# Two chunks transposed by TensorE instead of DMA at the turn from the recurrent layer to the feed-forward layer, with new orders of loads, norms and squares around it

## The diff under test

The normed tiles of chunks 1 and 2 of the second half are transposed by TensorE between its value products, and copied out of PSUM by ScalarE (tiles 0 and 2) and VectorE (tiles 1 and 3); chunks 3 and up keep the DMA transpose. Chunk 2's x is loaded after q of chunk 2; SyncE's order around it follows. The second half of the value weights is loaded in two parts. The squares for chunk 0's norm of the second half go from ScalarE to VectorE. In the first half chunk 1's convolution uses banks 0 to 7 in order, the copies out of it are split evenly between ScalarE and VectorE, and four scans of chunk 0 stand between the norms of chunk 1. The lists of ScalarE, VectorE and GpSimd for chunks 1 to 3 of the second half are reordered, and chunk 3 is written out ahead of the loop.

```diff
 def conv_bank(c, t):
-            return (t + 4) % 8 if c <= 1 else t % 4
+            if c == 0:
+                return (t + 4) % 8
+            return t if c == 1 else t % 4
+        def n3_bank(c, s):
+            return s if c == 1 else (6 + s) % 8
...
 sync_program
             on.wait_ge("sqrt", 2 * NCH)
             for s in range(SUB):
                 load_X(1, s)
-            on.wait_ge("hs", 8 * NCH)
-            for s in range(SUB):
-                load_X(2, s)
             store_o(LAST, 0)
             store_o(LAST, 1)
             load_q(2, 0)
             store_o(LAST, 2)
             load_q(2, 1)
             store_o(LAST, 3)
-            for s in range(SUB):
-                transpose_t3(1, s)
             load_q(2, 2)
             load_q(2, 3)
+            on.wait_ge("hs", 8 * NCH)
+            for s in range(SUB):
+                load_X(2, s)
             for s in range(SUB):
                 load_q(3, s)
+            for s in range(SUB):
+                store_y(0, s)
+                load_X(3, s)
+            for s in range(SUB):
+                load_q(4, s)
+            for s in range(SUB):
+                transpose_t3(3, s)
...
 gpsimd_program
+                    on.wait_ge("hs", 8 * LAST + 4)
+                    weight(fvb[:, 0:2 * D], "fv", "w_fvb", 4 * D, 6 * D)
                     q_scale(1)
                     on.wait_ge("hs", 8 * NCH)
-                    weight(fvb, "fv", "w_fvb", 4 * D, 8 * D)
+                    weight(fvb[:, 2 * D:4 * D], "fv", "w_fvb", 6 * D, 8 * D)
...
 tensor_program
                 if c == 0:
+                    conv(1, 0)
                     on.wait_ge("sgi", 8)
-                    conv(1, 0)
                     conv(1, 1)
...
+            def features_n3(c, s, j):
+                on.wait_ge("n3", SUB * c + s + 1)
+                if c == 1:
+                    on.wait_ge("oe", SUB * LAST + 2 + s // 2 + 1)
+                else:
+                    on.wait_ge("sgf", SUB + (2 if j < 4 else 3))
+                to_features(n3, s, n3_bank(c, s))
...
+                if c == 1:
+                    features_n3(2, 0, 2)
+                    features_n3(2, 1, 3)
...
+                    if c == 0 and s in (2, 3):
+                        on.wait_ge("lnx", 3 * SUB + (s - 1))
+                        on.wait_ge("lnv", s - 1)
+                    if c == 1 and s == 1:
+                        on.wait_ge("lnx", 3 * SUB + 3)
+                        on.wait_ge("lnv", 3)
+                    if c == 1 and s == 2:
+                        on.wait_ge("lnx", 3 * SUB + 4)
+                        on.wait_ge("lnv", 4)
                     token_pair(ka, fv, "pv", s, ff_bank(2 * s))
+                    if c == 0 and s in (0, 1):
+                        features_n3(1, 2 * s, 4 + 2 * s)
+                        features_n3(1, 2 * s + 1, 5 + 2 * s)
+                    if c == 1 and s == 0:
+                        features_n3(2, 2, 4)
+                        features_n3(2, 3, 5)
...
 scalar_program (chunk 1's part of the new order)
             evict_o(LAST, 3)
+            feature_major(3, 0)
             square_o(2, 0)
             square_o(2, 1)
             square_v(0, 0)
+            feature_major(3, 2)
+            square_q(2, 0)
             square_o(2, 2)
-            square_q(2, 0)
-            square_o(2, 3)
             square_q(2, 1)
             norm4(0, 0)
+            square_o(2, 3)
...
 vector_program
+            def square_x2v(s):
+                on.wait_ge("x2", s + 1)
+                on.wait_ge("tr1%d" % s, 16 * (LAST - 1))
+                v.scalar_tensor_tensor(ln1[:, s, :], xin[:, s, :], 1.0 / D, xin[:, s, :], ALU.mult, ALU.mult,
+                                       accum_out=sx2[:, s:s + 1]).then_inc(S["sx0"], 1)
+            def feature_major_v(c, s):
+                on.wait_ge("pt", SUB * (c + 2) + s + 1)
+                on.wait_ge("fh", c)
+                v.tensor_copy(fF[:, :, HALO + s * 128:HALO + (s + 1) * 128],
+                              tbank(n3_bank(c, s)).rearrange("p (m t) -> p m t", m=KC)
+                              ).then_inc(S["lnv"], 1)
...
-            for s in range(SUB):
-                ln1_stats(1, s)
-                if s % 2 == 1:
-                    ln1_norm(1, s - 1)
-                    ln1_norm(1, s)
+            ln1_stats(1, 0)
+            ln1_stats(1, 1)
+            scan_r(0, 0)
+            ln1_norm(1, 0)
+            ln1_norm(1, 1)
+            ln1_stats(1, 2)
+            scan_r(0, 1)
+            ln1_stats(1, 3)
+            scan_r(0, 2)
+            ln1_norm(1, 2)
+            ln1_norm(1, 3)
+            scan_r(0, 3)
...
             square_k(0, 0)
             square_k(0, 1)
+            evict_v(0, 0)
+            feature_major_v(1, 1)
             mul_q(2, 0)
             mul_q(2, 1)
+            feature_major_v(1, 3)
             shift_diff(1)
-            evict_v(0, 0)
             mix_k(1)
```

More of the change, by code:

```diff
@@ L43 @@
     "pt", "pc", "pr", "pi", "po", "pk", "pf", "pv",
-    "lnx", "sgr", "sgi", "xc", "es", "eg", "sqrt", "hb", "oe", "sqo", "sqq",
+    "lnx", "lnv", "sx0", "sgr", "sgi", "xc", "es", "eg", "sqrt", "hb", "oe", "sqo", "sqq",
     "sx", "n3", "rl", "sgf", "sv", "n4",
@@ L182, in n_xc @@
             if c == 1:
-                return 4 + (t + 1 if t < 4 else 5 + (t - 4) // 2)
-            return 10 + 8 * (c - 2) + t + 1
+                return 4 + t // 2 + 1
+            return 8 + 8 * (c - 2) + t + 1
         def by_act(c, s):
@@ L296, in sync_program @@
             store_o(LAST, 3)
-            for s in range(SUB):
-                transpose_t3(1, s)
             load_q(2, 2)
             load_q(2, 3)
+            on.wait_ge("hs", 8 * NCH)
+            for s in range(SUB):
+                load_X(2, s)
             for s in range(SUB):
                 load_q(3, s)
-            for c in range(1, NCH):
+            for s in range(SUB):
[5 more added lines that the diff above has]
+                transpose_t3(3, s)
+            for c in range(2, NCH):
                 for s in range(SUB):
@@ L307, in sync_program @@
                         load_X(c + 2, s)
-                if c == 1:
+                if c + 3 < NCH:
                     for s in range(SUB):
-                        transpose_t3(2, s)
+                        load_q(c + 3, s)
+                if c + 2 < NCH:
                     for s in range(SUB):
-                        load_q(4, s)
-                if c == 2:
-                    for s in range(SUB):
[L315 to L322, removed]
+                        transpose_t3(c + 2, s)
             for s in range(SUB):
@@ L390, in ln3_rstd @@
                 ts(tmp[:, 2, i:n], tmp[:, 1, i:n], -1.0, LN_EPS)
-                on.wait_ge("sx", n)
+                if c == 0:
+                    on.wait_ge("sx0", n)
+                else:
+                    on.wait_ge("sx", n - SUB)
                 tt(tmp[:, 3, i:n], tmp[:, 2, i:n], sx2[:, i:n], ALU.add)
@@ L468, in gpsimd_program @@
             q_scale(3)
-            for s in range(1, SUB):
-                ln4_rstd(1, s)
+            ln4_rstd(1, 1)
             ln3_rstd(3)
+            ln4_rstd(1, 2)
+            ln4_rstd(1, 3)
             q_scale(4)
             ln4_rstd(2, 0)
+            ln4_rstd(2, 1)
             ln3_rstd(4)
-            ln4_rstd(2, 1)
-            for c in range(3, NCH):
+            ln4_rstd(2, 2)
+            ln4_rstd(2, 3)
+            q_scale(5)
+            ln4_rstd(3, 0)
+            ln3_rstd(5)
+            ln4_rstd(3, 1)
+            for c in range(4, NCH):
                 ln4_rstd(c - 1, 2)
@@ L495, in feature_group, with to_features @@
                 mm.then_inc(S[sem], 1)
-            def to_features(src, s):
+            def to_features(src, s, b=None):
+                b = s if b is None else b
                 for m in range(KC):
-                    mm = pe.transpose(tbank(s)[:, m * 128:(m + 1) * 128], src[:, s, m * 128:(m + 1) * 128],
+                    mm = pe.transpose(tbank(b)[:, m * 128:(m + 1) * 128], src[:, s, m * 128:(m + 1) * 128],
                                       ident[:, :])
@@ L556, in tensor_program @@
                 if c <= 1:
-                    on.wait_ge("xcv", 4 + 2 * c)
+                    on.wait_ge("xcv", 4 + 4 * c)
                 on.wait_ge("xc", n_xc(c, KC - 1))
@@ L632, in tensor_program @@
                         token_pair(hb, ow, "po", s, out_bank(LAST, s), 8 * LAST)
+                if c == 1:
+                    features_n3(2, 0, 2)
+                    features_n3(2, 1, 3)
                 on.wait_ge("w_fva", 16)
-                on.wait_ge("w_fvb", 16)
+                on.wait_ge("w_fvb", 32)
                 on.wait_ge("ka", 2 * (c + 1))
@@ L673, in feature_major @@
                     on.wait_ge("hl1", 1)
+                if j >= 3:
+                    on.wait_ge("fh", j - 2)
+                b = n3_bank(j - 2, s) if j >= 3 else s
                 a.activation(ln1F[:, :, HALO + s * 128:HALO + (s + 1) * 128],
```

(166 more changed lines are left out.)

## The program it belongs to

```python
# layer 1, per sequence; every _layernorm has no weights
x1 = _layernorm(x)
x_conv = causal_depthwise_conv(x1, taps=4) + bias
r_t = sigmoid(x_conv @ Wr.T + br);  i_t = sigmoid(x_conv @ Wi.T + bi)
a_t = sigmoid(log_a) ** (8 * r_t)
b_t = sqrt(clip(1 - a_t * a_t, 1e-6)) * (i_t * x_conv)
log_A = clip(cumsum(log(a_t)), -80);  A = exp(log_A)
h = A * cumsum(b_t * exp(-log_A))
x = x + _layernorm(_rmsnorm(h @ out_w.T, norm_w))
# layer 2
n = _layernorm(x);  n_prev = n shifted by one token
xr = mu_r * n + (1 - mu_r) * n_prev;  xk = mu_k * n + (1 - mu_k) * n_prev
out = sigmoid(xr @ W_r.T) * (square(relu(xk @ W_k.T)) @ W_v.T)
y = x + _layernorm(out)
```

## Where the time went without the edit

| | before |
|---|---|
| time, median of 3 runs (lowest to highest) | 789.79 us (789.27 to 791.95) |
| the profiled execution's own time, and its span | 790.55 us, 789.0 us |
| spans of the 8 cores | 782.0 to 789.0 us |
| TensorE busy (matmul) | 716.1 us, 91% |
| VectorE, ScalarE, GpSimd busy | 596.7, 586.8, 208.5 us |
| TensorE busy, 420 to 460 us | 27.36 of 40 us |
| TensorE busy, 480 to 520 us | 29.15 of 40 us |
| TensorE busy, 540 to 580 us | 28.60 of 40 us |

### Profiler output for the unedited kernel

The page is one execution under the profiler, slowest core; times in us unless marked ns, Lnnn a source line. Parts: engine busy times, 40 slices in busy tenths (PEclk is TensorE's granted clock), DMA queues, the critical chain, the costliest instruction groups (busy, mean ns, idle before and its releaser), DMA issues.

```text
span 789.0 us, 13114 instructions; the slowest of 8 cores (782.0 to 789.0 us)
## 1 busy us (share of the span) xinstructions
PE 716.1 (91%) x4232; PEld 323.3 (41%) x4232; DVE 596.7 (76%) x806; ACT 586.8 (74%) x717; POOL 208.5 (26%) x406
## 2 busy tenths in 40 slices
PE   6888999999999999989997598698779999999993
PEld 3443444444444444435443243243234444444441
DVE  5589999989999999959982773875869696955414
ACT  3459888898998989899875468276696969682524
POOL 3003020110303015020021361560642436250304
PEclk9999999999999999999999899899799999999998
DMA  8990727472361626289559639076374555340202
GB/s 193 223 203 26 188 108 197 151 149 94 88 160 75 160 107 143 99 193 163 151 148 229 157 107 247 21 237 137 108 213 159 162 176 181 125 135 27 106 1 107
DMA packets 80180, 111.52 MB, mean 141 GB/s; under 512 B 57840, under 2 KB 57840, under 8 KB 79472
## 3 DMA queue, kind: packets, MB, share of 16 engines
q1 hardware_dynamic: 78240, 98.10, 42.3%
q0 software_dynamic: 1872, 12.58, 9.8%
HBM read 76.06 MB, written 33.55 MB: 139 GB/s over the span
## 4 chain that ended last, share of the span: by engine, by line
PE 55%; ACT 11%; DVE 10%; issue 10%; POOL 5%; SPq 4%; DMA 4%; DVEq 0%; POOLq 0%; ACTq 0%
PE PS L524 28%; PE PS L493 24%; SPq L233 4%; ACT junk L655 3%; DVE gb L1117 3%; PE PS L511 2%; POOL tmp L338 2%; ACT gb L713 2%; DMA y<-qt 1%; DMA ln1F<-ln 1%; DVE ln L1150 1%; DVE qt L1129 1%; ACT tb L690 1%; DMA xin<-x 1%; ACT dq L723 1%
## 5 line engine op out<-in xcount | busy, mean ns | idle before, releaser
L493 PE MATMUL PS<-xc,w_a 128*128 128x512 bf16 x1024 | 233.7, 390 | 27.9 <-DVE xc L1159 15.4
L493 PEld LDWEIGHTS PS<-xc,w_a 128*128 128x128 bf16 x1024 | 101.8, 100 | 157.5 <-issue 44.3
L493 PE MATMUL PS<-xc,w_b 128*128 128x512 bf16 x512 | 114.1, 383 | 5.3 <-ACT r L683 5.3
L524 PE MATMUL PS<-w_c,hb 128*128 128x512 bf16 x512 | 113.2, 379 | 1.0 <-DVE hb L1117 0.8
L1079 DVE TENSOR_TENSOR_SCAN ub<-r,ub,c 128x512 f32<-128x512 bf16 x64 | 82.2, 1284 | 7.9 <-DVE r L1073 2.1
L655 ACT ACTIVATE junk<-qt 128x1024 bf16<-128x1024 f32 x64 | 67.1, 1054 | 19.7 <-DVE qt L1129 12.5
L493 PEld LDWEIGHTS PS<-xc,w_b 128*128 128x128 bf16 x512 | 50.1, 98 | 66.6 <-issue 8.5
L524 PE MATMUL PS<-fvd,dq 128*128 128x512 bf16 x256 | 66.5, 383 | 10.2 <-ACT w_c L792 4.6
L524 PEld LDWEIGHTS PS<-w_c,hb 128*128 128x128 bf16 x512 | 49.1, 98 | 61.5 <-issue 4.6
L354 POOL TENSOR_SCALAR tmp<-mv 128x2 f32<-128x2 f32 x16 | 10.8, 677 | 235.8 <-DVE mv L1049 235.8
L1129 DVE SCALAR_TENSOR_TENSOR qt<-qt,nw 128x1024 f32<-128x1024 f32 x32 | 38.1, 1220 | 40.1 <-ACT junk L655 39.8
(11 more groups left out here) (117 smaller groups left out, 1102.7 us busy)
## 6 DMA issues: line engine op xcount, KB each, us to landing
y<-ob SPq DMA_DIRECT2D x60, 512.0 KB, 3.1
xin<-x SPq DMA_DIRECT2D x44, 512.0 KB, 6.3
qt<-y SPq DMA_DIRECT2D x32, 512.0 KB, 6.0
ub<-x SPq DMA_DIRECT2D x12, 512.0 KB, 7.4
gb<-x SPq DMA_DIRECT2D x8, 512.0 KB, 4.4
w_a<-wr POOLq DMA_DIRECT2D x4, 512.0 KB, 10.8
w_b<-wi POOLq DMA_DIRECT2D x4, 512.0 KB, 21.2
w_c<-ow POOLq DMA_DIRECT2D x1, 2048.0 KB, 20.2
```

What stands on the lines that cost most here:

```text
L493: mm = pe.matmul(bank(m if b is None else b), w[:, (m * KC + k) * 128:(m * KC + k + 1) * 128], act[:, k, :], start=(k == 0), stop=(k == KC ...
L524: mm = pe.matmul(bank(b + half), act[:, k, s * 128:(s + 1) * 128], rhs(k, half * 512), start=(k == 0), stop=(k == KC - 1))
```

## Measured

New time over old: 0.985, so faster.

The changed kernel takes 778.19 us (777.8 to 779.19, four executions) against 790.18 us: a ratio of 0.985 (95% interval 0.9832 to 0.9869), 11.9 us of the 790.2. The profiled execution took 777.8 us, its slowest core's span is 776.3 us; TensorE is busy 712.1 us of it, VectorE 604.9, ScalarE 583.9. The kernel before had four executions, 789.27 to 791.95 us.

The account below looks back on a forecast made before the run. It targeted TensorE's waits, 38.7 us between 400 and 600 us, most where chunks 1 and 2 begin. 11 + 4 + 7 + 2 + 2.5 - 4.6, about 22 us off 789.8, gave 768 us, 755 to 780 in 8 of 10.

Parts of the forecast that it names:

- Transposes on TensorE: Start of chunks 1 and 2, second half: 11 of 15.4 us mixed-tile wait back, for 4.6 us added TensorE work.
- The loads of q that were to come 10 us earlier: Loads for chunks 2 and 3: issued some 10 us earlier without transposes in the DMA queue, so statistics run ahead.
- Weights in two parts: Value weights' second half, first part loaded before the last scans: 4 of the 4.6 us wait come back.
- Waits in chunks 2 to 4 for the output tile and the squared key: Second half: with loads issued earlier, 7 us back of waits of 7.0 and 5.4 us.
- for the gate: Second half: 2 us back of TensorE's waits on the gate, as statistics run ahead.
- The start: First half, chunk 1's convolved tile: other banks and earlier scans return 2.5 of the 3.0 us wait.

## Looking back

### Why the prediction was right in direction and wrong in its terms

The main cause of the gain is not the one that I named. Moving the loads of chunk 2's x behind q (the raw product with `out_w`, which goes to DRAM and comes back), loading the second half of the value weights in two parts and squaring chunk 0 on VectorE, without the transposes on TensorE and the new orders of chunks 1 to 3, gave a ratio of 0.9891 (0.9871 to 0.991), 8.6 of the 11.9 us that the whole change gave. With the transposes alone given back to the DMA queue, the median span of the changed kernel's cores rose by only 1.9 us, from 774.05 to 775.9. The turn into the feed-forward layer, from TensorE's last product with `out_w` to chunk 1's key product, was held up by traffic: beside 2 MB of x that nobody needed yet the stores of q took 8.9 us to land and the weights 15.0 on the slowest core. The stores and loads of q behind them came late and in a bunch, and the four DMA transposes were issued into that bunch. With the loads moved and no other help for the transposes the stores landed in 3.5 us, and on one and the same core the transposes were issued from 428.35 over 5.5 us in place of from 430.56 over 8.8. The turn took 39.8 to 43.4 us on the eight cores before, 36.9 to 37.7 with these moves alone, 35.8 and 35.9 on two cores with all but the transposes on TensorE, and 33.1 to 35.1 with everything.

The prediction was 768 us in a range of 755 to 780, with faster at 0.91; 778.2 us lies in the range, near its upper end, and the gain is 12 where the sum said 22. That it lies there is partly luck: the move of x and of the squares, which gave much of the 12, had no price in the sum. By its terms:

- Transposes on TensorE, 11 us back of the 15.4 us wait for the mixed tile (the key product's input, in chunks 1 and 2), at a price of 4.6. The wait did shrink to 3.8, and the price is right (1.06 us for two calls, 4.3 for eight). But the step took the slow issue of the DMA transposes for a property of theirs, and it was the queue's: with them back on it the changed kernel lost 1.9 us, not the 6.4 that the two figures leave. The loads of q that were to come 10 us earlier by the transposes' leaving came 8.3 us earlier with the transposes still there (419.45 in place of 427.73 us on the same core), once the loads of x were moved.
- Weights in two parts, 4 us. The wait of 4.6 us went, but with the weights in one load again it came back on three of eight cores only, with 1.0 to 1.3 us, and the kernel lost about 1.5 us, within its uncertainty: the moved loads of x had made most of the room for the weights. Nor do these 4 us add to the 11: after the value products TensorE still stood 6.1 to 10.2 us for the mixed tile, so by these rows starting them sooner alone would have made that wait longer. On six of the eight cores the first products behind the wait for the weights had also run at the lower level of TensorE's clock, 0.43 us each against 0.22; that is gone too, and lay ahead of the same wait.
- Waits in chunks 2 to 4 for the output tile and the squared key, 7 us, and for the gate, 2. This is the step that failed most. They came to 7.0 and 5.4 us before; after, they and a new wait for VectorE's squares of the keys (0.9 before) come to 4.3, 5.2 and 5.2; the waits for the gate went from 4.6 to 3.2. With chunk 2's half of the transposes' gain and price (5.5 + 7 + 2 - 2.3), about 12 of the sum's 22 us belonged between chunk 1's key product and chunk 5's; this stretch took 200.0 us before and 198.2 after in the median of the cores. Two of these waits, taken away by mending VectorE's order, came back as 4.3 us at the gate product and 2.3 and 2.5 us at the next key product, and the cores' median span fell by 0.75 us: there VectorE's additions to x wait for GpSimd's scale of chunk 3 (3.1 us), and the mix for the gate behind them waits with them.
- The start, 2.5 us. No gain of it is seen: with the start as it was the changed kernel's cores had the same median span, 774.05 us. The copy of the convolved tile held TensorE 2.65 us by VectorE where it had been 3.0 by ScalarE, and the sigmoids 2.9 where it had been 1.7.
- Not in the sum: the squares of chunk 0's norm. ScalarE's four squares, 4.3 us, delayed a sigmoid in the last recurrent chunk, and TensorE waited 3.6 us for it; with the squares on VectorE the wait is gone, and putting them back cost 2.45 us in the cores' median span.

The 8.6 us of loads and squares and the 1.9 us for the transposes leave some 1.4 us for the new orders of the lists, the start and what the parts share; the orders were not undone alone, so their own part stays open. So does what each load is worth by itself: each undone alone in the changed kernel cost 1.2 to 1.5 us with overlapping intervals, less than the two together seem to bring (8.6 less the 2.45 of the squares), which may be because no DMA transposes stand in the queue there any more, or because either of them alone clears most of it; neither was moved alone in the kernel before.

### What to carry to other kernels

When transfers on the critical path look slow, look first at what else is issued in the 20 us before and whether it is needed then: a load moved behind the ones that are waited for can give more than replacing the slow transfer. Here the moves (with the squares) gave 8.6 us, the replacement about 2. A wait is credited to a change only if the engine behind it has nothing else late: where several engines with fixed lists form one chain, take away one wait in an experiment before counting the next ones as gains. And a list item moved from one engine to another can be worth a good part of its length, though neither engine is the bottleneck, if it stood ahead of something that TensorE waits for: the squares, 4.3 us long, were worth 2.45.

### What the runs showed of the hardware

The same four DMA transposes of 128 tokens took 7.8, 6.8, 3.4 and 3.0 us from issue to landing on one core before: the first two were issued while stores and loads of q of 512 KB each were in flight, the third as the last of these stores landed. In the run that had only the loads and the squares moved they took 3.9, 3.5, 3.1 and 2.8 on the same core, and the stores 3.5 in place of 8.7. So a DMA transpose took about twice as long beside plain transfers, and the issue of one alone held SyncE for 4.3 us in place of 1.3; the median of the four (5.1 and 3.3 us) hides it.
